# Weighing the values in pairs of groups, every eight units, in an attention and expert kernel on one core

## The chip, the cores and the metric

The kernel runs on one core of one Trainium2 chip. The metric is the device time of one launch in microseconds (us), from the first to the last instruction and the little that lies around them. Lower is better. A core has five engines that run their own instruction streams and meet at semaphores: TensorE (PE, matmuls), VectorE (DVE), ScalarE (ACT), GpSimd (POOL) and SyncE (SP, which here only starts transfers).

## The reference, cut to what matters

The input is 16 images of 128 channels and 1024 tokens. For each image:

```
xs   = layernorm over channels, read as (T=1024, C=128)
q,k,v = xs @ Wq, Wk, Wv                 # 8 heads of 16
att  = softmax(q k^T / 4, over 1024 keys)
out  = concat(att @ v) @ Wproj + bproj
x    = x + out
t    = tokens of x
x    = t + mixture(layernorm(t))        # 16 experts, two per token, 128 -> 512 -> 128
```

Every head needs a 1024 x 1024 table of scores, its row maxima, the exponentials, and the weighing of v by them. The change is in this last step, `att @ v`.

## The kernel before, in words

The program has two parts. The first is attention with the routing of the tokens to experts, image by image; the second passes 272 blocks of tokens through the experts and adds the results up. The change touches only the first.

An image is called a batch `b` and is cut into four stages of 32 units, 128 units in all. A stage is one group of four heads and one half (512) of the queries. In each unit PE does two matmuls side by side on the two halves of its rows. One (`max_unit`, L1279) makes 512 scores for 128 queries, of which VectorE takes the maximum (`take_max`, L858); it runs 45 units ahead (`LEAD`). The other (`score_unit`, L1303) makes the scores of 128 keys for 512 queries, with the maxima already subtracted, and ScalarE exponentiates them into `probs` (`exp_unit`, L714). Each of the two has a ring of three banks of PSUM (`RING = 3`): `max_unit` waits until VectorE has taken the maximum from three units before, and `score_unit` until ScalarE has done the exponential from three units before.

Four units are the four heads of one block of 128 keys, and are called a group. `weigh(b, n)` (L1307) multiplies group n's exponentials by the padded values, and adds into one bank, `ps_pv`. It issues four matmuls, one per head, each into 32 of the bank's 128 rows; in the trace each of them shows as two instructions, so that a group has eight. A stage has eight groups. When the last is in, VectorE divides (`divide`, L883, steps in units 4 to 7 of the next stage): its first step transposes `ps_pv` (L890), and the first group of the next stage waits for that (L1315). `probs` has room for 16 units, and `exp_unit` waits at every fourth unit for the group from 16 units before to be weighed.

The order of all this on PE is written out: in each unit first `max_unit`, then `score_unit`, then a `weigh` if the table `WEIGH_AT` names one for the unit, then the other matmuls of the unit. These prepare the next image (transposes of x in units 1 and 5, projections to q, k and v between units 33 and 54) or end the one before (projection out in units 13 and 17, transposes of tokens in 20 and 22, logits in 36, counts in 77), and once a stage they transpose the row maxima (unit 24 of the stage, L1289). VectorE's order is written out too: `take_max` in each unit, and behind it a step of other work in most units of the first two stages and in some of the others (layernorm statistics L906 and L911, the division, the residual, the routing).

Before, `WEIGH_AT` places group n at unit 4n + 6 of its stage, the first at unit 7, and the last of a stage at unit 2 of the next. A stage's weighs are so at units 2, 7, 10, 14, 18, 22, 26 and 30.

Of the kernel before, what the change touches and what calls it, by code (L numbers as in the profile page):

```python
# [31 lines left out]
NORMS = 14  # L32
BUSY = (3, 4, 5, 6, 7, 18, 19, 20, 21)

WEIGH_AT = [None] * UNITS
for _n in range(-1, UNITS // 4 - 1):
    WEIGH_AT[4 * _n + 6 if _n else 7] = _n

# [54 lines left out]
def metaformer(nc, x, wq, wk, wv, wproj, bproj, wgate, w1, w2, out):  # L95
    ctx = ExitStack()
    with ctx:  # L97
# [1141 lines left out]
        def _(pe):  # L1239
# [67 lines left out]
            def weigh(b, n):  # L1307


                s, i = n // 8, n % 8  # L1310
                g = s % STAGES // 2
                bb = b + s // STAGES
                if i == 0:

                    wait(pe, norm_steps, norms_before(b, s - 1) + 1)  # L1315
                    wait(pe, v_placed, 2 * bb + g + 1)
                wait(pe, exp_done, SLOTS * b + 4 * n + 4)
                for h in range(HG):

                    last = nc.tensor.matmul(ps_pv[32 * h:32 * h + 32, :], v_pad[:, i, HG * g + h, :],  # L1320
                                            probs[:, (4 * n + h) % PRING, :], start=(i == 0), stop=(i == TB - 1),
                                            skip_group_check=True)
                last.then_inc(pv_done, 1)
# [54 lines left out]
            def batch(b, first, last):  # L1378
                freed[0] = (m_copied, STAGES * b + 1)
                for u in range(SLOTS):  # L1380
                    if not (last and u + LEAD >= SLOTS):
                        max_unit(b, u + LEAD)
                    score_unit(b, u)


                    n = WEIGH_AT[u % UNITS]
                    if n is not None and not (first and u // UNITS * 8 + n < 0):
                        weigh(b, u // UNITS * 8 + n)
                    if not last:
                        if u == 1:  # L1390
                            transpose_x(b + 1, 0)
                        if u == 5:
                            transpose_x(b + 1, 1)
                        if u == 33:
                            project_qk(b + 1, 0)
                        if u == 41:
                            project_qk(b + 1, 1)
                        if u == 44:
                            project_qk(b + 1, 2)
                        if u == 48:  # L1400
                            project_qk(b + 1, 3)
                        if u == 51:
                            project_v(b + 1, 0)
                        if u == 54:
                            project_v(b + 1, 1)
                    if not first:
                        if u == 13:
                            project_out(b - 1, 0)
                        if u == 17:
                            project_out(b - 1, 1)  # L1410
                        if u == 20:
                            transpose_tokens(b - 1, 0)
                        if u == 22:
                            transpose_tokens(b - 1, 1)
                        if u == 36:
                            logits(b - 1)
                        if u == 77:
                            count_tokens(b - 1)
                    if u % UNITS == MSLOT and not (last and u > 96):
                        rows_of_maxima(b, u // UNITS + 1)  # L1420
# [3 lines left out]
            for b in range(1, B - 1):  # L1424
                batch(b, False, False)
            batch(B - 1, False, True)
            weigh(B, -1)
            project_out(B - 1, 0)
            project_out(B - 1, 1)
# [95 lines left out]
```

## Time and profile before

| | |
|---|---|
| median of 3 runs | 2415.11 us (2413.58 to 2417.74) |
| the profiled execution | 2417.75 us, span 2416.0 us |
| PE busy | 2132.5 us, 88% |
| DVE busy | 1891.5 us, 78% |
| ACT busy | 1471.8 us, 61% |
| attention part | from about 64 to 1738 us of the span |

A row of the timeline gives the start, the duration, the engine, the line, the operation with its shapes, how many instructions are merged into the row, and in square brackets how long the engine stood idle before it and what released it. A row of windows gives the busy time of each engine in a stretch, the granted clock of PE (1.00 is 2.4 GHz, 0.50 is 1.2 GHz) and the share of the transfers. Ends of matmuls are modelled: the start of the next one tells more than the end of the last.

### The profile page before, as it was taken

How to read it: one execution, taken by the hardware profiler on the slowest of the kernel's cores; microseconds unless marked ns; L12 is line 12 of the kernel's file. 1: busy time of each engine (PE TensorE's matmuls, PEld its weight loads, DVE VectorE, ACT ScalarE, POOL GpSimd, SP SyncE). 2: the span in 40 equal slices, each digit the busy share in tenths (PEclk: the TensorE clock that was granted, in tenths of full speed). 3: DMA queues.
4: the chain of work that ended last, by engine and by line, in shares of the span. 5: the costliest groups of instructions: out<-in, count | busy, mean ns of one | idle time of the engine just before them, and what ended most of it. 6: DMA issues, size and time to landing. Idle time of an engine off the chain costs nothing. (4 is left out here: it accounts for less than half of the span.)

```text
span 2416.0 us, 49467 instructions
## 1 busy us (share of the span) xinstructions
PE 2132.5 (88%) x14610; PEld 1169.3 (48%) x14610; DVE 1891.5 (78%) x4599; ACT 1471.8 (61%) x2881; POOL 1058.3 (44%) x1649
## 2 busy tenths in 40 slices
PE   6999999899999989999998999998829999999953
PEld 3333333333333333333333333333329999999952
DVE  6899998999999899989899998999425555555544
ACT  1677777777777776777777777777604444444410
POOL 3204445344444534444453444443455555555520
PEclk9999999999999999999999999999859999999975
DMA  4223322222332323233232323322152222222258
GB/s 119 46 40 64 66 41 67 40 65 50 67 67 41 67 40 64 51 67 67 40 68 40 66 53 63 58 40 59 65 150 69 69 69 69 70 70 69 70 156 278
DMA packets 134679, 170.39 MB, mean 71 GB/s; under 512 B 31118, under 2 KB 101140, under 8 KB 134450
## 3 DMA queue, kind: packets, MB, share of 16 engines
q1 hardware_dynamic: 117618, 134.24, 26.0%
q0 software_dynamic: 16896, 34.12, 4.0%
q8 instruction: 82, 1.34, 0.2%
q14 instruction: 83, 0.68, 0.1%
HBM read 64.86 MB, written 48.86 MB: 47 GB/s over the span
## 5 line engine op out<-in xcount | busy, mean ns | idle before, releaser
L858 DVE TENSOR_REDUCE sb_m_red<-banks 128x1 f32<-128x512 f32 x2048 | 1325.0, 677 | 154.9 <-PE banks L1279 153.3
L714 ACT ACTIVATE sb_arena_a<-banks 128x512 f32<-128x512 f32 x2048 | 1114.9, 599 | 445.0 <-PE banks L1303 421.6
L1279 PE MATMUL banks<-sb_arena_b 62*128 62x512 f32 x2048 | 815.6, 468 | 105.0 <-DVE sb_m_red L858 92.1
L1303 PE MATMUL banks<-sb_arena_b 64*128 64x512 f32 x2048 | 807.4, 463 | 7.2 <-ACT sb_arena_a L714 7.0
L1279 PEld LDWEIGHTS banks<-sb_arena_b 62*128 62x128 f32 x2048 | 347.1, 188 | 771.4 <-DVE sb_m_red L858 660.7
L1320 PE MATMUL banks<-sb_arena_a,sb_arena_d 128*32 128x512 f32 x4096 | 551.6, 611 | 6.5 <-ACT sb_arena_a L714 0.7
L653 POOL DMA_INDIRECT sorted_rows<-sb_rows,sb_place x256 | 250.5, 978 | 343.9 <-PE banks L1303 314.7
L697 POOL DMA_INDIRECT expert_out<-sb_arena_d x272 | 289.3, 1064 | 236.9 <-DVE sb_arena_d L1182 179.2
L1303 PEld LDWEIGHTS banks<-sb_arena_b 64*128 64x128 f32 x2048 | 338.0, 185 | 28.4 <-ACT sb_arena_a L714 28.1
L1448 PE MATMUL banks<-sb_arena_d,sb_arena_c 128*128 128x128 f32 x2176 | 289.1, 276 | 0.0
L1457 PE MATMUL banks<-sb_arena_c 128*128 128x128 f32 x2176 | 287.7, 275 | 0.0
L834 ACT ACTIVATE sb_arena_c<-banks 128x512 f32<-128x512 f32 x272 | 162.4, 597 | 172.0 <-PE banks L1448 172.0
L1448 PEld LDWEIGHTS banks<-sb_arena_d,sb_arena_c 128*128 128x128 f32 x2176 | 266.1, 193 | 0.0
L1457 PEld LDWEIGHTS banks<-sb_arena_c 128*128 128x128 f32 x2176 | 265.3, 192 | 0.0
L1184 DVE TENSOR_SCALAR sb_arena_d<-banks,sb_arena_d 128x128 f32<-128x128 f32 x272 | 94.8, 348 | 143.0 <-PE banks L1457 141.7
L1171 DVE COPY sb_arena_c<-sb_arena_a 128x512 f32 x272 | 114.8, 422 | 94.6 <-issue 79.4
L827 ACT ACTIVATE sb_arena_d<-banks 128x128 f32<-128x128 f32 x272 | 75.4, 277 | 146.1 <-PE banks L1440 146.1
L1320 PEld LDWEIGHTS banks<-sb_arena_a,sb_arena_d 128*32 128x32 f32 x4096 | 80.9, 108 | 151.9 <-issue 71.2
L553 POOL TENSOR_SCALAR sb_arena_d<-sb_v_st 128x512 f32<-128x512 f32 x32 | 19.6, 614 | 273.3 <-PE banks L1320 256.6
L1174 DVE COPY sb_arena_c<-sb_arena_b 128x512 f32 x272 | 119.4, 439 | 0.0
L1440 PE MATMUL banks<-sb_ident,sb_arena_d 128*128 128x128 f32 x272 | 74.7, 274 | 39.1 <-DMA sb_arena_d<-sorted_rows 39.1
L1259 PE MATMUL banks<-sb_xt,sb_wq_r 128*128 128x512 f32 x128 | 76.1, 677 | 9.8 <-POOL sb_xt L535 7.8
(144 smaller groups left out, 1632.4 us busy)
## 6 DMA issues: line engine op xcount, KB each, us to landing
sb_arena_b<-sb_arena_c SPq DMA_DIRECT2D x768, 64.0 KB, 2.3
sb_arena_d<-sorted_rows SPq DMA_DIRECT2D x272, 66.0 KB, 1.8
sb_arena_a<-expert_out SPq DMA_DIRECT2D x32, 512.0 KB, 5.6
sb_x_in<-in_x_dram SPq DMA_DIRECT2D x16, 512.0 KB, 3.8
sb_res<-in_x_dram SPq DMA_DIRECT2D x16, 512.0 KB, 3.5
sb_x_all<-sb_res SPq DMA_DIRECT2D x16, 512.0 KB, 3.1
out_dram<-sb_arena_a SPq DMA_DIRECT2D x16, 512.0 KB, 3.6
expert_out<-sb_arena_d POOLq DMA_INDIRECT x272, 2.3
```

The costliest lines, as they stand in the source:

```text
L653: nc.gpsimd.indirect_dma_start(out=sorted_rows[:, :], out_offset=bass.IndirectOffsetOnAxis(ap=place[:, k, j:j + 1], axis=0), in_=rows[:, k ...
L697: nc.gpsimd.indirect_dma_start(out=expert_out[:, :], out_offset=bass.IndirectOffsetOnAxis(ap=blk_dest[:, s % WR:s % WR + 1], axis=0), in_= ...
L714: nc.scalar.activation(probs[:, u % PRING, :], ps_score[:, u % RING, :], ACT.Exp, scale=SCALE).then_inc(exp_done, 1)
L834: nc.scalar.activation(hid[:, s % 2, :], ps_h[:, s % 2, :], ACT.Relu).then_inc(hid_done, 1)
L858: nc.vector.tensor_reduce(out=m_red[:, s % 2, at:at + 1], in_=ps_max[:, m % SLOTS % RING, :], axis=AX.X, op=ALU.max).then_inc(max_taken, 1)
L1171: nc.vector.tensor_copy(w1_blk[:, s % WR, :], w1_all[:, bass.ds(e, 1), :].rearrange("p a h -> p (a h)")).then_inc(w1_copied, 1)
L1174: nc.vector.tensor_copy(w2_blk[:, s % WR, :], w2_all[:, bass.ds(e, 1), :, :].rearrange("p a c d -> p (a c d)")).then_inc(w2_copied, 1)
L1279: nc.tensor.matmul(ps_max[:, m % SLOTS % RING, :], qs[rows_of, g, l, half * HALF + t * P:half * HALF + (t + 1) * P], ks[rows_of, g, l, kh ...
L1303: nc.tensor.matmul(ps_score[:, u % RING, :], ks[rows_of, g, l, i * P:(i + 1) * P], qs[rows_of, g, l, half * HALF:(half + 1) * HALF], start ...
L1320: last = nc.tensor.matmul(ps_pv[32 * h:32 * h + 32, :], v_pad[:, i, HG * g + h, :], probs[:, (4 * n + h) % PRING, :], start=(i == 0), stop ...
L1448: last = nc.tensor.matmul(ps_h[:, s % 2, c * P:(c + 1) * P], w1_blk[:, s % WR, c * P:(c + 1) * P], blk_xt[:, s % 2, :], start=True, stop=True)
L1457: last = nc.tensor.matmul(ps_o[:, s % WR, 0:P], hid[:, s % 2, c * P:(c + 1) * P], w2_blk[:, s % WR, c * P:(c + 1) * P], start=(c == 0), st ...
```

## The change

Groups 0 and 1, 2 and 3, 4 and 5, 6 and 7 of a stage are weighed together, one behind the other, at the place that the second of them had: units 10, 18 and 26 of their stage, and unit 2 of the next. The second of a pair stays where it was, and the first comes four units later (the first group of a stage three). Behind the last image both groups of the last pair stand after the loop. The number of instructions is the same on every engine.

```diff
-WEIGH_AT = [None] * UNITS
-for _n in range(-1, UNITS // 4 - 1):
-    WEIGH_AT[4 * _n + 6 if _n else 7] = _n
+
+WEIGH_AT = [()] * UNITS
+for _n in range(-2, UNITS // 4 - 2, 2):
+    WEIGH_AT[4 * _n + 10] = (_n, _n + 1)
...
-                    n = WEIGH_AT[u % UNITS]
-                    if n is not None and not (first and u // UNITS * 8 + n < 0):
-                        weigh(b, u // UNITS * 8 + n)
+                    for n in WEIGH_AT[u % UNITS]:
+                        if not (first and u // UNITS * 8 + n < 0):
+                            weigh(b, u // UNITS * 8 + n)
...
             batch(B - 1, False, True)
+            weigh(B, -2)
             weigh(B, -1)
```

The order on PE changes alike in every stage. The first place is units 78 to 83 of a batch, in its third stage; L1279 is `max_unit`, L1303 `score_unit`, L1320 `weigh`. Before:

```order
L1279 MATMUL banks<-sb_arena_b 128x512
L1303 MATMUL banks<-sb_arena_b 128x512
L1320 MATMUL banks<-sb_arena_a,sb_arena_d 32x512 x4
L1279 MATMUL banks<-sb_arena_b 128x512
L1303 MATMUL banks<-sb_arena_b 128x512
L1279 MATMUL banks<-sb_arena_b 128x512
L1303 MATMUL banks<-sb_arena_b 128x512
L1279 MATMUL banks<-sb_arena_b 128x512
L1303 MATMUL banks<-sb_arena_b 128x512
L1279 MATMUL banks<-sb_arena_b 128x512
L1303 MATMUL banks<-sb_arena_b 128x512
L1320 MATMUL banks<-sb_arena_a,sb_arena_d 32x512 x4
```

The same units after the change, on PE, where each line number is higher by one:

```order
L1280 MATMUL banks<-sb_arena_b 128x512
L1304 MATMUL banks<-sb_arena_b 128x512
L1280 MATMUL banks<-sb_arena_b 128x512
L1304 MATMUL banks<-sb_arena_b 128x512
L1280 MATMUL banks<-sb_arena_b 128x512
L1304 MATMUL banks<-sb_arena_b 128x512
L1280 MATMUL banks<-sb_arena_b 128x512
L1304 MATMUL banks<-sb_arena_b 128x512
L1280 MATMUL banks<-sb_arena_b 128x512
L1304 MATMUL banks<-sb_arena_b 128x512
L1321 MATMUL banks<-sb_arena_a,sb_arena_d 32x512 x8
```

The weigh behind the first pair of matmuls has moved behind the fifth, so that eight weighing matmuls of the program (sixteen in the trace) stand in a row.

The second place is PE in units 17 to 19 of a batch, where the projection out (L1329) lies in front of a weigh. Before:

```order
L1279 MATMUL banks<-sb_arena_b 128x512
L1303 MATMUL banks<-sb_arena_b 128x512
L1329 MATMUL banks<-sb_wp_sb,sb_arena_c 128x128 x4
L1279 MATMUL banks<-sb_arena_b 128x512
L1303 MATMUL banks<-sb_arena_b 128x512
L1320 MATMUL banks<-sb_arena_a,sb_arena_d 32x512 x4
L1279 MATMUL banks<-sb_arena_b 128x512
L1303 MATMUL banks<-sb_arena_b 128x512
```

And after, on PE, in the same units:

```order
L1280 MATMUL banks<-sb_arena_b 128x512
L1304 MATMUL banks<-sb_arena_b 128x512
L1330 MATMUL banks<-sb_wp_sb,sb_arena_c 128x128 x4
L1280 MATMUL banks<-sb_arena_b 128x512
L1304 MATMUL banks<-sb_arena_b 128x512
L1321 MATMUL banks<-sb_arena_a,sb_arena_d 32x512 x8
L1280 MATMUL banks<-sb_arena_b 128x512
L1304 MATMUL banks<-sb_arena_b 128x512
```

Between the projection and the two weighs there is still one unit alone; the weigh that stood at unit 14 is now here.

The third place is PE at the end of the last image, before (the last `score_unit`s, and the projection out behind them):

```order
L1320 MATMUL banks<-sb_arena_a,sb_arena_d 32x512 x4
L1303 MATMUL banks<-sb_arena_b 128x512 x4
L1320 MATMUL banks<-sb_arena_a,sb_arena_d 32x512 x4
L1303 MATMUL banks<-sb_arena_b 128x512
L1320 MATMUL banks<-sb_arena_a,sb_arena_d 32x512 x4
L1329 MATMUL banks<-sb_wp_sb,sb_arena_c 128x128 x8
```

And after, on PE:

```order
L1304 MATMUL banks<-sb_arena_b 128x512 x8
L1321 MATMUL banks<-sb_arena_a,sb_arena_d 32x512 x8
L1304 MATMUL banks<-sb_arena_b 128x512 x5
L1321 MATMUL banks<-sb_arena_a,sb_arena_d 32x512 x8
L1330 MATMUL banks<-sb_wp_sb,sb_arena_c 128x128 x8
```

The weigh that stood in front of the last unit is now behind it, with the last one.

## Rows read from the trace of the kernel before

**Rows 1.** The page: busy time, share of the span and instructions of each engine.

```profile
PE 2132.5 (88%) x14610; PEld 1169.3 (48%) x14610; DVE 1891.5 (78%) x4599; ACT 1471.8 (61%) x2881; POOL 1058.3 (44%) x1649
```

**Rows 2.** The page, costliest groups: shapes and count | busy, mean ns | idle before.

```profile
L858 DVE TENSOR_REDUCE sb_m_red<-banks 128x1 f32<-128x512 f32 x2048 | 1325.0, 677 | 154.9 <-PE banks L1279 153.3
```

**Rows 3.** Windows of one batch, stages 1, 2, 3, 0: PE, PEld, DVE, ACT, POOL.

```profile
618.88:648.27 29.39, 26.89 (x166) 10.79 (x166) 26.01 (x61) 20.73 (x40) 12.77 (x18) 1.00 0.12 28
648.27:671.80 23.53, 21.44 (x150) 7.92 (x148) 21.53 (x44) 18.66 (x37) 12.87 (x39) 1.00 0.36 62
671.80:695.54 23.74, 21.72 (x142) 8.13 (x140) 21.64 (x41) 17.98 (x35) 8.24 (x10) 1.00 0.13 33
695.54:723.76 28.22, 25.81 (x166) 10.94 (x164) 26.83 (x74) 19.67 (x37) 13.94 (x22) 1.00 0.52 104
```

**Rows 4.** Timeline of PE in stage 3, one period of four units.

```profile
680.45 0.49 PE L1279 MATMUL banks<-sb_arena_b 62*128 62x512 f32 x1 [0.30 <-DVE sb_m_red L858]
...
680.88 1.07 PE L1320 MATMUL banks<-sb_arena_a,sb_arena_d 128*32 128x512 f32 x8
681.87 0.50 PE L1279 MATMUL banks<-sb_arena_b 62*128 62x512 f32 x1
...
682.21 0.62 PE L1279 MATMUL banks<-sb_arena_b 62*128 62x512 f32 x2
...
683.15 0.50 PE L1279 MATMUL banks<-sb_arena_b 62*128 62x512 f32 x1 [0.31 <-DVE sb_m_red L858]
```

**Rows 5.** Timeline of DVE in the same period.

```profile
679.71 2.48 DVE L858 TENSOR_REDUCE sb_m_red<-banks 128x1 f32<-128x512 f32 x4 [0.21 <-PE banks L1279]
682.40 0.69 DVE L858 TENSOR_REDUCE sb_m_red<-banks 128x1 f32<-128x512 f32 x1 [0.22 <-PE banks L1279]
```

**Rows 6.** Timeline of PE, one weigh, cut at 684.01 and at 684.04.

```profile
683.58 0.64 PE L1320 MATMUL banks<-sb_arena_a,sb_arena_d 128*32 128x512 f32 x4
683.58 1.04 PE L1320 MATMUL banks<-sb_arena_a,sb_arena_d 128*32 128x512 f32 x5
```

**Rows 7.** Timeline of PE, a weigh with a projection to v behind it.

```profile
845.72 0.61 PE L1279 MATMUL banks<-sb_arena_b 62*128 62x512 f32 x2
...
846.26 1.06 PE L1320 MATMUL banks<-sb_arena_a,sb_arena_d 128*32 128x512 f32 x8
847.26 1.16 PE L1265 MATMUL banks<-sb_wv_sb,sb_xt 128*128 128x128 f32 x8
848.35 0.49 PE L1279 MATMUL banks<-sb_arena_b 62*128 62x512 f32 x1
```

**Rows 8.** Timeline of DVE beside it.

```profile
845.91 0.69 DVE L858 TENSOR_REDUCE sb_m_red<-banks 128x1 f32<-128x512 f32 x1 [0.74 <-PE banks L1279]
...
848.88 0.69 DVE L858 TENSOR_REDUCE sb_m_red<-banks 128x1 f32<-128x512 f32 x1 [0.73 <-PE banks L1279]
```

**Rows 9.** Timeline of DVE from the division of stage 3 to unit 3.

```profile
674.63 0.70 DVE L900 STREAM_TRANSPOSE sb_arena_c<-sb_arena_c 128x512 f32<-128x512 f32 x1
675.25 4.24 DVE L858 TENSOR_REDUCE sb_m_red<-banks 128x1 f32<-128x512 f32 x7
...
694.33 1.29 DVE L858 TENSOR_REDUCE sb_m_red<-banks 128x1 f32<-128x512 f32 x2 [0.73 <-PE banks L1279]
```

**Rows 10.** Timeline of PE at units 1 and 2 behind that stage.

```profile
691.78 0.66 PE L1251 MATMUL banks<-sb_ident,sb_x_in 128*128 128x128 f32 x4
692.37 0.50 PE L1279 MATMUL banks<-sb_arena_b 62*128 62x512 f32 x1
...
692.80 1.07 PE L1320 MATMUL banks<-sb_arena_a,sb_arena_d 128*32 128x512 f32 x8
```

**Rows 11.** Timeline of ACT in the last stage, where no maxima are left.

```profile
1733.65 2.06 ACT L714 ACTIVATE sb_arena_a<-banks 128x512 f32<-128x512 f32 x4 [0.55 <-PE banks L1303]
```

**Rows 12.** Window of two us behind the logits of one batch.

```profile
832.00:834.00 2.00, 2.00 (x12) 0.50 (x4) 1.93 (x6) 0.69 (x2) 1.92 (x5) 0.50 0.60 238
```

**Rows 13.** Timeline of PE, the weigh in it.

```profile
831.50 1.93 PE L1320 MATMUL banks<-sb_arena_a,sb_arena_d 128*32 128x512 f32 x8
```

## The prediction

> **What bounds the kernel now.** I read four views, from wide to narrow. The page's busy shares come first [rows 1]: PE is the busiest engine with 88%, VectorE has 78%, and neither is full. The groups by line say who holds whom [rows 2]: VectorE's 2048 maxima take 1325 us, and nearly all of VectorE's idle time in front of them, 153.3 us, is spent waiting for `max_unit` on PE. Then the windows, one for each stage of a batch from one division to the next [rows 3]: VectorE is busy for 26.01 of 29.39 us, 21.53 of 23.53, 21.64 of 23.74 and 26.83 of 28.22. So it is idle for 3.38 + 2.00 + 2.10 + 1.39 = 8.87 us in a batch of 104.88. What VectorE has to do does not change here, so the time of a batch grows or shrinks by what this idle time does. That is the quantity to predict.
>
> Last comes the timeline of a stretch in stage 3 where nothing else runs, with PE [rows 4] beside VectorE [rows 5]. The reader is to see a closed loop with a period of four units. VectorE starts a maximum at 679.71. PE gets that bank back and starts the fourth `max_unit` at 680.45, 0.74 later, after standing idle for 0.30. The weigh starts 0.43 later, at 680.88; the next `max_unit` 0.99 later, at 681.87; and VectorE can take it 0.53 later, at 682.40. The sum is 2.69 us. VectorE by itself would need four starts of 0.597 (2.48 for four, of which the last counts its full 0.69), which is 2.39. The ring of three banks is therefore just too short for one weigh: VectorE has emptied it 0.21 to 0.22 us before PE delivers again. PE in turn waits 0.30 us once in each round. Both wait, and the loop is the bound.
>
> **The change part by part.** It removes no instruction. In each eight units it takes away one break in the flow of `max_unit`s and makes the other break about twice as long. The ring stays at three banks.
>
> The length of the double break. A weigh is two rounds of four matmuls that run side by side. The second round's first matmul starts between 684.01 and 684.04, where the first round's started at 683.58 [rows 6], so a round costs about 0.45. The second weigh of a pair then adds two more rounds, 0.90, to the 0.99 of the first: 1.89. No two weighs stand behind each other in this trace, so I bound the addition: 0.84, if a round costs only the 0.42 by which its end moves (from 0.64 behind the start of the first weigh to 1.06 or 1.07), and 0.99, if the second weigh costs what the first does. I take 0.90, the nearest by rows, since it rests on starts.
>
> The period of eight units. Behind a break three `max_unit`s fill the ring, and the fourth starts 0.74 behind the first maximum; numbers five to eight follow at VectorE's pace of 0.597. Then come 0.43, the pair of weighs with 1.89, and 0.53: 0.74 + 4 x 0.597 + 0.43 + 1.89 + 0.53 = 5.98, against 2 x 2.69 = 5.38. A pair costs 0.60 us (0.54 to 0.69 by the bounds). Seen from VectorE: when the last `max_unit` before the break starts, VectorE has work for 3 x 0.597 + 0.69 - 0.74 = 1.74, and its next maximum comes after 0.43 + 1.89 + 0.53 = 2.85, so it is idle for 1.11 behind each pair, where it is now idle twice for 0.21.
>
> The trace has nearly this break already: a weigh with a projection to v behind it, from 846.26 to 848.35, is 2.09 long [rows 7], and VectorE, which had begun the first of three maxima at 845.91, stands idle for 0.73 in spite of small steps of other work [rows 8]. That is the row that convinces me most.
>
> With 256 pairs the plain price is 256 x 0.60 = 154 us. Two things beside it change the sum: other work of VectorE in the four units before a pair shortens the idle time, and other matmuls of PE in front of a pair lengthen it. By stages, in idle time of VectorE:
> - Stage 3, from its division on: at unit 10 the transposition L900 holds VectorE for 0.62 more (674.63 to 675.25) [rows 9], which leaves 1.11 - 0.62 = 0.49; units 18 and 26 give 1.11 each. At unit 2 behind it x is transposed in unit 1: PE spends 0.59 + 0.43 more in front of the weigh [rows 10], VectorE has one maximum of 0.60 more: 1.11 + 0.42 = 1.53 (now 0.73 at 694.33 [rows 9]). Together 4.24 instead of 2.10.
> - Stage 2: VectorE is busy beyond its 32 maxima for 21.53 - 19.2 = 2.3 us, nearly all of it before unit 10. I put 0.6 there, 1.1 at each of the three other pairs, and 0.2 behind the counts: 4.1 instead of 2.00.
> - Stage 1: other work of VectorE is 26.01 - 19.2 = 6.8, or 0.21 a unit. In front of unit 10 stands a projection to q. I put 1.1, 0.7, 0.9 and 0.55 behind the pairs, and 3.0 behind logits, projections and row maxima, most of what is there now: 6.25 instead of 3.38.
> - Stage 0: other work is 7.6 or 0.24 a unit. I put nothing at unit 10, where the same L900 and three statistics lie, 0.5, 0.9 and 1.1 behind the other pairs, and 0.8 elsewhere: 3.3 instead of 1.39.
>
> The sum is 17.9 instead of 8.87, or 9.0 a batch. Each idle spell that goes gives up 0.09 of overlap between two maxima (0.69 against 0.597), and three or four go: 8.7. Over 16 batches this is 140 us. Stages 0 and 1 are estimates from averages, and I keep half of their 4.8 us a batch as doubt, 38 us either way.
>
> What costs nothing, and why. The wait of a stage's first group for L890 goes, but at unit 7 VectorE has the steps of the division to do and PE waits for it there anyway. The ring of `probs`: the group that comes four units later is weighed at unit 4n + 10, and the exponential that needs its place is that of unit 4n + 16, so six units lie between. The division reads `ps_pv` in unit 4, behind the pair of unit 2 as before. `place_v` on GpSimd waits 0.9 us longer, with tens of units to go before its values are used. SyncE's stacking is released by units and slows with them. In the last stage and a half no maxima are left, and the loop runs over ScalarE, which shows 0.55 idle per weigh [rows 11]. Its four exponentials start (2.06 - 0.60)/3 = 0.49 apart and the period is 2.60, so a pair costs 0.65 + 4 x 0.49 + 0.42 + 1.89 + 0.53 = 5.45 against 5.20, only 0.25: about 2 us less for five pairs. Behind the last unit one weigh more remains, of which the wait for the last exponential covers most: nothing.
>
> So 140 - 2 = 138. The profiled execution took 2417.75 (span 2416.0 and 1.75 around it): 2417.75 + 138 = 2555.8. It lies 2.64 above the median of the runs, so I predict 2553.
>
> A row speaks for the change as well. A weigh starts 0.43 behind the pair of matmuls in front of it, where a next pair of matmuls follows after 0.34 (681.87 to 682.21 [rows 4]), and a weigh is left 0.54 behind the start of its second round, not 0.45: 0.09 on either side. "TensorEngine Tiling (Array Packing)" in the Trainium skill says under "Key Properties" that changing the tiling mode drains the TensorE; the trace agrees with these 0.09. If PE alone were the bound, half of 512 changes would go, in and out: 256 x 0.18 = 46 us less. That is the third rival.
>
> **The rivals.**
> 1. Only stages 2 and 3 pay. VectorE's other work in stages 0 and 1 would cover the longer breaks. For it: 0.21 to 0.24 a unit is there. Against it: rows 8 show 0.73 with such work. It gives (2.14 + 2.1) x 16 = 68: about 2483.
> 2. PE's clock falls. Behind the logits it was at 0.50 (1.2 GHz) from 832 to 834 [rows 12], after 16 narrow matmuls, and the weigh there took 1.93 instead of 1.06 [rows 13]. With the change PE waits in five units of eight in a row. If the clock fell on one pair in each stage, that pair would take 1.89 more: 64 x 1.89 = 121 on top, about 2674; if only behind the logits of the batches that keep it now, 10 to 20 more, inside my range. Against it: single units at 0.6 us, four in a row, leave the clock at 1.00 in stage 3 today [rows 3]. The section "Why this matters for your kernels" of "TensorE: Matmul & The Clock Gate" in the Trainium skill says that gaps between bursts of matmuls bring the clock back down; the gaps here are 0.3 us each, and no run yet shows what many of them do.
> 3. Faster. PE is the bound after all, the longer breaks hide in the ring, and the saved changes count: 2415 - 46 = 2369. It decides if VectorE's idle time behind a pair stays under 0.42, twice that of today. For it: PE's 88%. Against it: PE's own 0.30 us of waiting in each round.
> 4. Nothing moves: VectorE's idle behind a pair is just the two it replaces, 0.42: 2415.
>
> **How the numbers follow.** Forecast 80%, with its own range of 2510 to 2590 (123 to 158 by the bounds, and 38 of doubt, not all at once). Rival 1 has 8%, rival 2 6%, rival 3 3%, rival 4 3%. The range for 8 in 10 is 2495 to 2600: it takes in the tails of the forecast and part of rival 1. A measurement of this kernel tells 0.2%, some 5 us, from no change: faster 3%, same 3%, slower 94%.
>
> **What would show it.** In the windows from one division to the next VectorE's busy time stays and its idle time rises, most in stages 2 and 3, each to about 4. In stage 3 PE starts two weighs 0.99 and 0.90 long, the next `max_unit` 1.9 behind the first, and VectorE shows one idle of 1.1 in eight units, while PE's idle of 0.30 appears at four or five units in a row instead of one. ScalarE's wait for scores grows by the same. The prediction is wrong if VectorE's idle behind a plain pair is under 0.7, if the second weigh takes less than 0.84 or more than 0.99, or if rows at 0.50 of the clock appear away from the logits.

## The result and the profile after

The changed kernel takes 2690.09 us (median of 8 runs, 2686.95 to 2693.89), the kernel before, run beside it, 2416.41. The ratio is 1.1134 [1.1122, 1.1146], 274 us slower. Forecast were 138 us more and at most 184. The sign was right and the size was not: half of the loss had no term in the sum.

The page of the changed kernel: its span, its busy times, PE's granted clock in 40 slices, and VectorE's maxima.

```profile
span 2689.4 us, 49467 instructions
...
PE 2291.1 (85%) x14610; PEld 1229.6 (46%) x14610; DVE 1898.8 (71%) x4599; ACT 1477.1 (55%) x2881; POOL 1058.5 (39%) x1649
...
PEclk9998998989898999889898989998895999999985
...
L859 DVE TENSOR_REDUCE sb_m_red<-banks 128x1 f32<-128x512 f32 x2048 | 1321.7, 678 | 419.0 <-PE banks L1280 416.0
```

Two things stand in it. VectorE is busy for only 7.3 us more than before, and its wait for `max_unit` has gone from 153.3 [rows 2] to 416.0 us: +262.7 of the 273.4 by which the span grew. So the quantity that the prediction chose holds nearly the whole loss. But PE, which issues the same 14610 instructions as in [rows 1], is busy for 158.6 us more. The clock row says why: eights are scattered over the first 29 slices. In the attention part PE spends 303.5 us more at a granted clock of 0.50 than before (324 against 20.5), and half of that is 152.

The windows of one image, stages 1, 2, 3 and 0, each from one division to the next (length, then busy times and counts of PE, PEld, DVE, ACT and POOL, the granted clock, the transfers' share and GB/s):

```profile
708.62:744.89 36.27, 31.70 (x166) 12.21 (x166) 26.77 (x61) 20.61 (x40) 11.54 (x16) 0.86 0.09 21
744.89:770.43 25.54, 22.13 (x150) 8.65 (x148) 21.43 (x44) 18.91 (x37) 13.38 (x39) 1.00 0.34 58
770.43:797.63 27.20, 23.92 (x142) 9.00 (x140) 21.39 (x41) 18.03 (x35) 8.03 (x10) 0.94 0.12 29
797.63:831.49 33.86, 28.43 (x166) 11.80 (x164) 26.94 (x74) 19.84 (x37) 14.85 (x24) 0.90 0.47 87
```

Beside [rows 3], stage 2 is the one with the clock at 1.00, and it is 2.01 longer, where 2.1 were forecast. The other three have clocks of 0.86 to 0.94 and are 6.88, 3.46 and 5.64 longer, where 2.9, 2.1 and 1.9 were forecast.

Inside stage 3, PE's first two pairs of weighs of the stage (units 10 and 18), rows of the timeline:

```profile
771.76 0.50 PE L1280 MATMUL banks<-sb_arena_b 62*128 62x512 f32 x1 [0.70 <-DVE sb_m_red L859]
...
772.47 0.50 PE L1280 MATMUL banks<-sb_arena_b 62*128 62x512 f32 x1 [0.20 <-DVE sb_m_red L859]
...
773.39 0.79 PE L1280 MATMUL banks<-sb_arena_b 62*128 62x512 f32 x1 [0.42 <-DVE sb_m_red L859]
...
774.11 3.20 PE L1321 MATMUL banks<-sb_arena_a,sb_arena_d 128*32 128x512 f32 x16
777.25 0.50 PE L1280 MATMUL banks<-sb_arena_b 62*128 62x512 f32 x1
...
778.52 0.50 PE L1280 MATMUL banks<-sb_arena_b 62*128 62x512 f32 x1 [0.30 <-DVE sb_m_red L859]
...
781.34 1.92 PE L1321 MATMUL banks<-sb_arena_a,sb_arena_d 128*32 128x512 f32 x16
783.19 0.50 PE L1280 MATMUL banks<-sb_arena_b 62*128 62x512 f32 x1
```

The second pair runs from 781.34 to 783.19: 1.85, where 1.89 were forecast. The first pair is the same work and lasts from 774.11 to 777.25, 3.14. Four windows around the two pairs:

```profile
769.00:773.00 4.00, 2.67 (x14) 0.93 (x10) 3.78 (x8) 3.15 (x6) 1.92 (x2) 1.00 0.09 31
774.00:777.00 3.00, 3.00 (x18) 0.59 (x16) 1.73 (x3) 0.60 (x1) 0.00 (x0) 0.54 0.00 0
777.30:781.30 4.00, 3.31 (x20) 1.36 (x16) 3.52 (x6) 3.48 (x7) 1.92 (x2) 1.00 0.05 17
781.30:783.20 1.90, 1.90 (x20) 0.43 (x18) 1.35 (x3) 0.77 (x2) 0.00 (x0) 1.00 0.11 36
```

Ahead of the first pair PE was busy for 2.67 of 4.00 us: it stood waiting for VectorE, which had the steps of the division between its maxima. Then the clock fell from 1.00 to 0.50 (1.2 GHz), 0.8 us before the pair began. Ahead of the second PE was busy for 3.31 of 4.00 us, and the clock stayed.

The kernel before has a weigh in this stretch. This is its window at the same place, from 1.43 us before the division's first step (671.80) on; PE is busy for 3.43 of 4.00 us:

```profile
670.37:674.37 4.00, 3.43 (x22) 1.09 (x18) 3.78 (x8) 2.80 (x6) 2.33 (x3) 1.00 0.14 48
```

The thin stretch does not decide alone. This is the same place in stage 2 of this image, in the changed kernel:

```profile
743.46:747.46 4.00, 2.65 (x14) 0.94 (x10) 3.77 (x8) 3.15 (x6) 2.91 (x2) 1.00 0.41 67
```

And rows of PE's timeline with the first pair of that stage, and with the pair of unit 2 of stage 3 in the image before:

```profile
748.28 1.92 PE L1321 MATMUL banks<-sb_arena_a,sb_arena_d 128*32 128x512 f32 x16
750.14 0.50 PE L1280 MATMUL banks<-sb_arena_b 62*128 62x512 f32 x1
...
644.13 3.34 PE L1321 MATMUL banks<-sb_arena_a,sb_arena_d 128*32 128x512 f32 x16
647.40 0.50 PE L1280 MATMUL banks<-sb_arena_b 62*128 62x512 f32 x1
```

In stage 2 PE was busy for 2.65 of 4.00 us, as little as ahead of the pair that fell, and the pair took 1.86 at full clock. The last fall lay 5.7 us before that pair. At unit 2 of stage 3 units in the plain rhythm of 0.60 us lie ahead, PE was busy for 3.35 of 4.00 us, and the pair took 3.27: the clock fell.

VectorE beside it:

```profile
773.88 1.84 DVE L859 TENSOR_REDUCE sb_m_red<-banks 128x1 f32<-128x512 f32 x3
777.78 4.87 DVE L859 TENSOR_REDUCE sb_m_red<-banks 128x1 f32<-128x512 f32 x8 [2.05 <-PE banks L1280]
783.73 0.69 DVE L859 TENSOR_REDUCE sb_m_red<-banks 128x1 f32<-128x512 f32 x1 [1.07 <-PE banks L1280]
...
789.94 4.88 DVE L859 TENSOR_REDUCE sb_m_red<-banks 128x1 f32<-128x512 f32 x8 [1.09 <-PE banks L1280]
...
796.42 1.29 DVE L859 TENSOR_REDUCE sb_m_red<-banks 128x1 f32<-128x512 f32 x2 [1.59 <-PE banks L1280]
```

Forecast for the four pairs of this stage were 0.49, 1.11, 1.11 and 1.53. Three came as 1.07, 1.09 and 1.59. The first came as 2.05, because of the clock.

Over the attention part the trace counts 77 such falls, before 6 (at the logits), and 324 us at 0.50, before 20.5. They recur in nearly every image at the same places: at the pairs of unit 10 of stage 0 (in 13 images), unit 26 of stage 0 (14), unit 10 of stage 1 (15, in 14 of them twice as long), unit 2 of stage 2 (13), and unit 2 or 10 of stage 3 (15). That is five a batch. No other pair falls regularly: the next pair after a fall keeps its clock. The longest that PE stood idle at once in the 5 us ahead of any of the 77 falls is 0.97 us. Unit 10 of stage 1 lies behind the logits, where the 6 falls of before are too; PE was busy there for about 3.5 of the 4 us ahead.

### The profile page after: what moved, and what is told of

It is laid out like the page before. It is cut to its first block and busy times, and to the rows that moved or that the text cites. A ratio compares the mean times of both kernels' runs of the same rounds, so it can differ in the third digit from the quotient of the medians.

```text
span 2689.4 us, 49467 instructions
## 1 busy us (share of the span) xinstructions
PE 2291.1 (85%) x14610; PEld 1229.6 (46%) x14610; DVE 1898.8 (71%) x4599; ACT 1477.1 (55%) x2881; POOL 1058.5 (39%) x1649
## 5 line engine op out<-in xcount | busy, mean ns | idle before, releaser
L859 DVE TENSOR_REDUCE sb_m_red<-banks 128x1 f32<-128x512 f32 x2048 | 1321.7, 678 | 419.0 <-PE banks L1280 416.0
L1280 PE MATMUL banks<-sb_arena_b 62*128 62x512 f32 x2048 | 877.7, 487 | 201.9 <-DVE sb_m_red L859 178.7
L1304 PE MATMUL banks<-sb_arena_b 64*128 64x512 f32 x2048 | 866.0, 480 | 2.6 <-ACT sb_arena_a L715 2.6
L1280 PEld LDWEIGHTS banks<-sb_arena_b 62*128 62x128 f32 x2048 | 365.6, 193 | 843.8 <-DVE sb_m_red L859 631.4
L1321 PE MATMUL banks<-sb_arena_a,sb_arena_d 128*32 128x512 f32 x4096 | 591.1, 703 | 0.0
L1304 PEld LDWEIGHTS banks<-sb_arena_b 64*128 64x128 f32 x2048 | 358.1, 191 | 21.0 <-ACT sb_arena_a L715 14.4
L1321 PEld LDWEIGHTS banks<-sb_arena_a,sb_arena_d 128*32 128x32 f32 x4096 | 119.1, 122 | 285.8 <-issue 189.0
L1260 PE MATMUL banks<-sb_xt,sb_wq_r 128*128 128x512 f32 x128 | 90.0, 792 | 13.9 <-POOL sb_xt L536 7.9
```

The costliest lines, as they stand in the source:

```text
L859: nc.vector.tensor_reduce(out=m_red[:, s % 2, at:at + 1], in_=ps_max[:, m % SLOTS % RING, :], axis=AX.X, op=ALU.max).then_inc(max_taken, 1)
L1280: nc.tensor.matmul(ps_max[:, m % SLOTS % RING, :], qs[rows_of, g, l, half * HALF + t * P:half * HALF + (t + 1) * P], ks[rows_of, g, l, kh ...
L1304: nc.tensor.matmul(ps_score[:, u % RING, :], ks[rows_of, g, l, i * P:(i + 1) * P], qs[rows_of, g, l, half * HALF:(half + 1) * HALF], start ...
```

## The experiments

Two causes were to be told apart and sized: the longer break that the ring of three cannot cover (the forecast's own term), and the falling clock (the prediction's second rival). The medians over the images in between, worked out from the starts of the division's first step, say what each run did to a stage. "Low" is the time at 0.50 in the attention part.

```
                    time us  ratio   stage 1  stage 2  stage 3  stage 0  falls  low us
before              2416     1       29.41    23.52    23.76    28.22      6     20.5
after               2690     1.1134  36.26    25.55    27.20    33.86     77    324
e1 repeated, 4 of 8 2639     1.0937  32.81    27.38    27.62    31.69     32    109
e8 repeated, table  2591     1.0727  32.28    25.55    25.64    30.80     21     78.5
e2 stages 2, 3 only 2535     1.0493  29.94    28.18    25.62    28.21     38    181
e3 two units apart  2477     1.0266  30.64    24.02    24.86    28.93     12     58
e7 half weighs      2398     0.9931  29.79    22.59    22.64    28.23     17     61
```

**e1: PE kept busier.** The changed kernel, in which `score_unit`'s matmul is issued twice in four units of eight, where PE waits. The second writes the same scores to the same place.

```diff
+                if u % 8 in (6, 7, 0, 1):
+                    nc.tensor.matmul(ps_score[:, u % RING, :], ks[rows_of, g, l, i * P:(i + 1) * P],
+                                     qs[rows_of, g, l, half * HALF:(half + 1) * HALF], start=True, stop=True)
```

> The changed kernel, with score_unit's matmul issued a second time (same operands, same bank) in the units u % 8 = 6, 7, 0, 1, where PE stands idle for about 0.3 us before each max_unit. Theory A: of the 274 us that the change cost, about 140 are the longer break (0.6 us for each of 256 pairs), and the rest is PE at the granted clock of 0.50, which falls in the slow stretch before a pair and makes the pair last twice as long. With more work in that stretch the clock stays at 1.00 and the time is 2545 to 2580, mean granted clock over 0.95. Rival B: the rest is the other matmuls and waits of stages 0 and 1, not the clock: the extra matmuls change nothing or cost, 2680 to 2740.

Measured: 2638.82 us, ratio 1.0937 [1.0921, 1.0954]. It is 51 us faster than the changed kernel although PE has 1024 matmuls more, and has 32 falls instead of 77. It misses its range: 32 falls remain, and where PE was not short of work the repeats themselves cost time. A stage 2 of this run with a fall:

```profile
721.00:748.39 27.39, 26.03 (x167) 10.90 (x164) 21.42 (x44) 19.15 (x37) 13.37 (x39) 0.94 0.32 54
```

VectorE's busy time is that of the changed kernel (21.42 against 21.43), the clock is 0.94, and stage 2, whose pair of unit 10 kept its clock in the changed kernel, now has a fall there. Without a fall stage 2 takes 26.1, against 25.54 without repeats: some 0.5 is the repeats' own price.

**e2: pairs in stages 2 and 3 alone.** The groups of stages 0 and 1 are weighed where they were before.

```diff
+PAIRED = (2, 3)
...
+                    now, prev = (PAIR_AT if k in PAIRED else SINGLE_AT), (PAIR_AT if (k - 1) % 4 in PAIRED else SINGLE_AT)
```

> Pairs only for the groups of stages 2 and 3, single weighs as before in stages 0 and 1. Theory A: stages 2 and 3 cost 2.0 and 1.9 us a batch by the break, 62 us together, and up to 30 more where the clock falls on their pairs: 2478 to 2510; stages 0 and 1 are as long as before (about 28.2 and 29.4). Rival B, that the loss comes from stages 0 and 1 and their other matmuls, gives the same 2478 without any fall of the clock, so the stage lengths decide less than the clock rows do.

Measured: 2534.52 us, 1.0493 [1.0477, 1.0509], 24 us above the upper end. Stages 2, 3 and 0 of one image:

```profile
685.05:713.05 28.00, 25.03 (x150) 9.38 (x148) 21.42 (x44) 18.80 (x37) 13.07 (x39) 0.88 0.31 52
713.05:738.69 25.64, 22.34 (x142) 8.73 (x140) 21.39 (x41) 18.04 (x35) 8.03 (x10) 1.00 0.12 31
738.69:766.90 28.21, 25.77 (x166) 10.94 (x164) 26.84 (x74) 19.68 (x37) 13.96 (x22) 1.00 0.53 104
```

Stage 0 has its 28.22 again, and stage 1 in the images without a fall its 29.4, so the loss is local to the stage where the pairs stand. Stage 3 takes 25.64 at a clock of 1.00, 1.90 more than in [rows 3]. The pair of unit 10 of stage 2, which never falls in the changed kernel, now does, in most images for twice as long as in a single fall, and the stage takes 28.00, 2.46 more than the 25.54 without. In the changed kernel a fall at unit 2 lies ahead of this pair in 13 images, in e2 in none. So a place that is safe in one order is not in another: it depends on what PE did before.

**e3: the first of a pair two units earlier.** The groups come at 4n + 8 and 4n + 10, so no two weighs stand behind each other.

```diff
-    WEIGH_AT[4 * _n + 10] = (_n, _n + 1)
+    WEIGH_AT[4 * _n + 8] = (_n,)
+    WEIGH_AT[4 * _n + 10] = (_n + 1,)
```

> The first group of a pair is weighed two units earlier (units 8, 16, 24 and 0), so that two units lie between the two weighs. Theory A: VectorE's idle time behind the second weigh is about 0.43 and behind the first 0.21, 0.64 in eight units where before has 0.42: 0.2 us a pair, 51 us, 2467, if the clock stays up; 2480 to 2540 if it still falls. Rival B (eight-unit rhythm itself costs, however the weighs lie): near 2690.

Measured: 2477.28 us, 1.0266 [1.0251, 1.0282], near the figure for a clock that stays (2467); 12 falls instead of 77. Two breaks of the old length, two units apart instead of four, cost 1.10 in stage 3 and 0.50 in stage 2, where the double break costs 1.9 and 2.0. The breaks' length and spacing is what the ring pays for, also without a changed clock.

**e4: the same repeats in the kernel before**, in units 37 and 38, behind its logits, where its 6 falls are.

```diff
+                if u in (37, 38):
...
```

> The kernel before, with score_unit's matmul issued twice in units 37 and 38, behind the logits, where the granted clock fell to 0.50 in 6 of 16 batches. Theory A: more work there keeps the clock up and takes away about 1.07 us in each of these: 2410, 0.25% faster. Rival B: the narrow matmuls of the logits set the clock, and the two extra matmuls change nothing (2416) or cost a few us (2420).

Measured: 2414.02 us, 1.0000 [0.9991, 1.0009]: nothing. Five falls remain, at units 38 to 42. The logits' narrow matmuls lie ahead of these units, and the repeats come too late or are too few. The forecast gain was wrong.

**e5 and e6: a ring of two.** If the break's length against the ring is what costs, a ring of two must make each break cost more in single weighs (e5), and a pair must then add little to it (e6). Both have repeats against falls, in the unit after a weigh in e5 and in five of eight units in e6.

```diff
+MRING = 2
...
-                wait(pe, max_taken, SLOTS * b + ring_free(m))
-                nc.tensor.matmul(ps_max[:, m % SLOTS % RING, :],
+                wait(pe, max_taken, SLOTS * b + m - MRING + 1)
+                nc.tensor.matmul(ps_max[:, m % SLOTS % MRING, :],
```

> The kernel before with a ring of two banks instead of three for the maxima, and score_unit's matmul issued twice in units u % 4 = 1 to keep the clock up. Theory A (the ring decides): the loop of four units becomes 0.74 + 2 x 0.597 + 0.43 + 0.99 + 0.53 = 3.88 less the one pace that the smaller ring takes away, that is 3.29 instead of 2.69; with VectorE's other work covering part of it 2640 to 2720. Clean stretches of stage 3 show 3.29 for four units.

> The changed kernel (pairs) with the same ring of two banks, and the extra matmuls in u % 8 = 5, 6, 7, 0, 1. Theory A: the loop of eight units is 0.74 + 5 x 0.597 + 0.43 + 1.85 + 0.53 = 6.54 against 2 x 3.29 = 6.58, so with this ring a pair costs nothing: stages 2 and 3 without a fall of the clock are as long as in the run with single weighs and a ring of two, within 0.5 us, where with a ring of three they are 2.0 and 1.9 longer. Rival B (pairs cost by themselves, whatever the ring): longer by about 2 us again.

Measured: e5 2707.49 us, 1.1207 [1.1181, 1.1233], as expected; e6 2939.31 us, 1.2177 [1.2156, 1.2197]. Eight units of a plain stretch in e5, from the first `max_unit` behind one weigh:

```profile
791.72 0.50 PE L1280 MATMUL banks<-sb_arena_b 62*128 62x512 f32 x1
...
794.03 1.06 PE L1324 MATMUL banks<-sb_arena_a,sb_arena_d 128*32 128x512 f32 x8
795.03 0.50 PE L1280 MATMUL banks<-sb_arena_b 62*128 62x512 f32 x1
...
798.33 0.50 PE L1280 MATMUL banks<-sb_arena_b 62*128 62x512 f32 x1
```

and in e6:

```profile
877.26 0.50 PE L1281 MATMUL banks<-sb_arena_b 62*128 62x512 f32 x1
...
882.13 1.92 PE L1325 MATMUL banks<-sb_arena_a,sb_arena_d 128*32 128x512 f32 x16
883.98 0.50 PE L1281 MATMUL banks<-sb_arena_b 62*128 62x512 f32 x1
```

The periods are 6.61 and 6.72 us, so a pair adds 0.11, where with the ring of three it adds 0.57 (5.95 in e8 below, against 5.38): with two banks VectorE is idle behind a single weigh already, and two singles cost about what a pair does. In a plain stretch the ring's arithmetic holds. On whole stages it was not decided: e6 has 54 falls and no stage 2 or 3 without one, and its stage 0, in the images without a fall, takes 34.94 against 32.33 in e5. That is 2.6 more, as much as with three banks. It was not expected. That VectorE's other work covers two short breaks better than one long one would explain it, but no run shows it. The repeats are a rival: e6 has 12 more of them in a stage, and PE is busy in its stage 0 for 31.06 us against 28.62.

**e7 and e8: the pairs with weighs of half the length, and with whole ones.** Both are the changed kernel with a table of repeats made from its falls. e7 leaves out half of the weighing: all groups but the first of a stage weigh 256 of the 512 queries.

```diff
+FILL = {32 * s + u: n for s in range(4) for u, n in ((6, 2), (7, 2), (8, 3), (9, 2))}
+FILL.update({u: 1 for u in (62, 63, 64, 65)})
+FILL.update({24: 3, 37: 1, 38: 3, 39: 3, 40: 3, 41: 2})
...
+                for _ in range(FILL.get(u, 0)):
...
```

In e7 beside it:

```diff
+                w = HALF if i == 0 else HALF // 2
...
-                    last = nc.tensor.matmul(ps_pv[32 * h:32 * h + 32, :], v_pad[:, i, HG * g + h, :],
-                                            probs[:, (4 * n + h) % PRING, :], start=(i == 0), stop=(i == TB - 1),
+                    last = nc.tensor.matmul(ps_pv[32 * h:32 * h + 32, 0:w], v_pad[:, i, HG * g + h, :],
+                                            probs[:, (4 * n + h) % PRING, 0:w], start=(i == 0), stop=(i == TB - 1),
```

> The changed kernel with weighs of half the columns (256 of 512) in all groups but the first of each stage: it leaves out half of the weighing, so that a pair lasts as long as one weigh before, 0.99 (1.44 where the first group is in it). Extra matmuls keep the clock up as in the next run. Theory A: the loop of eight units is 0.74 + 4 x 0.597 + 0.43 + 0.99 + 0.53 = 5.08, less than the 5.38 of before: 2360 to 2410, faster than before, as the length of the break is what costs. Rival B (pairing or the four units' delay of the first group costs): 2480 or more.

> The changed kernel with score_unit's matmul issued up to three times more in the units where PE stood idle longest in front of those pairs on which the clock fell (units 6 to 9 of each stage, 24, 37 to 41, 62 to 65 of a batch), and none where it had cost time in the first such run. Theory A: nearly all falls go (under 15 of 77), mean granted clock over 0.955, and what is left is the longer break, 9.6 us a batch: 2555 to 2590. Rival B: the falls are not set by what PE does in front of the pair: falls and time stay, 2640 or more.

Measured: e7 2397.67 us, 0.9931 [0.9915, 0.9948], in its range. A pair of halves makes a break as long as one whole weigh:

```profile
640.08 1.07 PE L1328 MATMUL banks<-sb_arena_a,sb_arena_d 128*32 128x256 f32 x16
641.08 0.50 PE L1283 MATMUL banks<-sb_arena_b 62*128 62x512 f32 x1
```

It starts 1.00 before the next `max_unit`, and comes half as often: stages 2 and 3 take 22.59 and 22.64, 0.9 and 1.1 less than before. So it is not the placing in pairs that costs, it is the length of the break. (e7 also takes half of the weighing off PE; it shows that the placing is free, not what a pair of whole weighs would cost.)

e8 takes 2590.76 us, 1.0727 [1.0705, 1.0749], just above its upper end of 2590, with 21 falls where under 15 were expected. It is 99 us faster than the changed kernel, with 736 matmul instructions more on PE. Its windows of one image:

```profile
680.14:712.41 32.27, 29.07 (x183) 13.48 (x184) 26.69 (x62) 20.82 (x40) 11.54 (x16) 1.00 0.10 24
712.41:737.93 25.52, 23.34 (x160) 9.97 (x158) 21.44 (x44) 18.88 (x37) 13.33 (x39) 1.00 0.34 58
737.93:763.56 25.63, 23.51 (x151) 9.89 (x149) 21.40 (x41) 18.04 (x35) 8.03 (x10) 1.00 0.12 31
763.56:795.89 32.33, 28.71 (x178) 13.17 (x176) 26.93 (x74) 19.81 (x37) 16.34 (x27) 0.95 0.46 91
```

Three stages are at a clock of 1.00, and each is within 0.3 us of the forecast stage (32.26, 25.63 and 25.88). VectorE in its stage 3, from the division on:

```profile
740.76 0.70 DVE L904 STREAM_TRANSPOSE sb_arena_c<-sb_arena_c 128x512 f32<-128x512 f32 x1
741.38 1.85 DVE L862 TENSOR_REDUCE sb_m_red<-banks 128x1 f32<-128x512 f32 x3
743.71 4.88 DVE L862 TENSOR_REDUCE sb_m_red<-banks 128x1 f32<-128x512 f32 x8 [0.48 <-PE banks L1283]
749.66 0.69 DVE L862 TENSOR_REDUCE sb_m_red<-banks 128x1 f32<-128x512 f32 x1 [1.08 <-PE banks L1283]
...
755.87 4.88 DVE L862 TENSOR_REDUCE sb_m_red<-banks 128x1 f32<-128x512 f32 x8 [1.08 <-PE banks L1283]
762.35 1.29 DVE L862 TENSOR_REDUCE sb_m_red<-banks 128x1 f32<-128x512 f32 x2 [1.60 <-PE banks L1283]
```

0.48, 1.08, 1.08 and 1.60, in sum 4.24, against the forecast's 0.49, 1.11, 1.11 and 1.53, in sum 4.24. From one maximum behind a break to the next, 743.71 to 749.66, are 5.95 us for eight units, where 5.98 were forecast. This is the run that sizes the two causes. It also shows by place that the repeats hold the clock up. Where they stand ahead of a pair, its falls are gone or nearly so: from 13 to 0 at unit 10 of stage 0, from 14 to 0 at unit 26, from 15 to 2 around unit 10 of stage 1, from 13 to 1 at unit 2 of stage 2, from 9 to 0 at unit 10 of stage 3. Of the 21 that remain, 13 are where none stand ahead: at unit 2 of stage 1 and units 2 and 18 of stage 3.

**e9 and e10: the opposite of the change.** The kernel before with each weigh cut into two halves of 256 queries, two units apart, so that a break is shorter than the ring. In both, part of the first group of each stage does not reach the sum. In e10 the last half of a stage comes a unit earlier and the first group's two halves stand a unit apart.

```diff
-    WEIGH_AT[4 * _n + 6 if _n else 7] = _n
+    for _part, _u in enumerate((4 * _n + 6, 4 * _n + 8) if _n else (7, 7)):
+        WEIGH_AT[_u % UNITS] += ((_n - 8 * (_u // UNITS), _part),)
```

> The opposite of the change, on the kernel before: each weigh is cut into two halves by columns (256 each), the first at the place of before (unit 4n + 6), the second two units later; the first group of a stage stays whole at unit 7. A break is then 0.54 instead of 0.99. Theory A (the length of the break against the ring): 0.43 + 0.54 + 0.53 = 1.50 is less than the 1.74 of work that VectorE has in the ring, so its idle time of 0.21 behind each weigh goes, and VectorE paces plain stretches with 2.39 per four units instead of 2.69: 2330 to 2390 in all, as PE has 0.19 more to do for each of 450 cuts. Rival B (what counts on PE is the number of changes between kinds of matmuls): 450 more cost 80 us, 2440 to 2500.

> As the run before it, but the second half of a stage's last group comes one unit earlier (unit 3 of the next stage, so that the division in unit 4 never waits for it), and the first group is cut too (units 7 and 8). Theory A: within 10 us of that run, lower if the division waited there; rival B: another 10 us more than it for 64 more cuts.

Measured: e9 2422.01 us, 1.0036 [1.0022, 1.0050], and e10 2435.23 us, 1.0082 [1.0068, 1.0096]. Both miss; e10 is 13 us above e9, near the 10 more of its rival. VectorE in stage 3 of e9:

```profile
677.14 7.23 DVE L859 TENSOR_REDUCE sb_m_red<-banks 128x1 f32<-128x512 f32 x12
```

Twelve maxima in a row without a gap, where [rows 5] has one idle in each four: the break has gone, and stage 3 takes 22.94 instead of 23.76. But stage 1 takes 30.76 instead of 29.41, and PE shows why:

```profile
618.99:649.72 30.73, 29.07 (x236) 12.81 (x235) 26.54 (x62) 20.55 (x40) 11.62 (x17) 1.00 0.11 27
...
673.68:696.59 22.91, 22.13 (x201) 8.76 (x200) 21.52 (x40) 18.40 (x34) 7.51 (x9) 1.00 0.14 35
```

PE is busy for 29.07 of 30.73 us in stage 1, where it was 26.89 of 29.39 [rows 3]. It is not the number of instructions: in e7 two halves one behind the other take 1.00, as one whole weigh does. What is left is that there are twice as many changes to the narrow matmuls and back, and in the stages with projections PE becomes the bound.

**e11 and e12: halves in stages 2 and 3 alone**, for ten groups; e12 also has the last group of stage 3 at unit 3 of the next image, where e11 has it at unit 2. The edit is that of e12; in e11 the third line has 6 in place of 7.

```diff
+HALVES = (19, 20, 21, 22, 25, 26, 27, 28, 29, 30)
...
+    if _n == 31:
+        _u = 4 * _n + 7
+    for _part, _v in ((0, _u), (1, _u + 2)) if _n in HALVES else ((2, _u),):
+        WEIGH_AT[_v % SLOTS] += ((_n - 32 * (_v // SLOTS), _part),)
```

> Weighs cut into two halves of 256 columns, two units apart, only where PE has time left: groups 3 to 6 of stage 2 and 1 to 6 of stage 3; all others whole and where they were before, the first of each stage too. Theory A: stage 3 is 0.8 us shorter as in the run with halves everywhere, the late part of stage 2 about 0.5, stages 0 and 1 as before: 16 x 1.2 = 19 less, 2392 to 2405. Rival B (a cut costs on PE what it saves on VectorE): 2411 to 2420.

> The same, and the last group of stage 3 is weighed in unit 3 of the next batch instead of unit 2, one unit further from the transposition of x in unit 1 and nearer to that in unit 5. Theory A: VectorE's idle times of 0.34 and 0.73 in units 2 and 3 shrink by 0.3 to 0.6 a batch: 5 to 10 less than the run before it. Rival: the break only moves next to the other transposition: within 3 us of it.

Measured: e11 2413.04 us, 0.9996 [0.9987, 1.0005], no change where 9 to 22 us were expected: stage 3 is 0.42 shorter by the medians and stage 2 is 0.35 longer; e12 2407.42 us, 0.9973 [0.9962, 0.9984], 5.6 less than e11, as expected. Stages 2 and 3 of e12:

```profile
644.02:667.86 23.84, 22.29 (x182) 8.53 (x180) 21.72 (x43) 18.91 (x37) 13.09 (x39) 1.00 0.36 61
667.86:690.84 22.98, 22.11 (x188) 8.62 (x186) 21.50 (x41) 18.28 (x35) 7.46 (x10) 1.00 0.15 36
```

Stage 3 gains 0.76 against [rows 3], stage 2 loses 0.31. Of the versions that leave nothing out, e12 is the only one that is faster than the kernel before, by 0.27%.

## Why the prediction was wrong in size

- **The break's length: right.** 1.85 in the changed kernel (781.34 to 783.19), forecast 1.89. The second weigh of a pair costs 0.86, against 0.99 for the first and a forecast of 0.90. The difference of 0.13 agrees with the rule of "TensorEngine Tiling (Array Packing)", "Key Properties", in the Trainium skill, that changing the tiling mode drains TensorE: between the two weighs of a pair nothing changes.
- **The period and VectorE's idle time behind a plain pair: right.** 5.95 against 5.98, and 1.07 to 1.09 against 1.11.
- **The sum over the stages: right in sum, with stage 0 too small and stage 1 right partly by luck.** Stages without a fall are longer than before by 2.03 (stage 2) and 1.88 (stage 3), forecast 2.1 and 2.14. Stages 1 and 0 without a fall stand in e8 alone, whose repeats are in them: 2.87 and 2.58, forecast 2.9 and 1.9. Stage 0 was one of the two estimated from averages. In sum 9.36 a batch, or 150 us for 16, against 140. The length of stage 1 came out right for a reason that the prediction did not have: in e8 VectorE is idle there for 32.27 - 26.69 = 5.58, where 6.25 were forecast, and is busy for 0.68 more than in [rows 3], where the forecast held its work fixed.
- **What costs nothing: right.** No new wait shows: VectorE's wait for `max_unit` holds 262.7 of 273.4 us.
- **Rival 2, the clock: the step that failed.** It had 6%, and its price, one fall in each stage, gave 2674. There are five falls a batch, some of double length, each costs less than priced, and the time was 2690; that the two lie near each other is in part luck. The forecast put this term at nothing away from the logits. The prediction's own sign of being wrong, rows at 0.50 away from the logits, is what the trace shows. The argument against it was that "single units at 0.6 us, four in a row, leave the clock at 1.00 in stage 3 today". That is a plain stretch, and it was taken for all stretches. In the plain stretches the clock mostly stays (777.30 to 781.30 above), though at unit 2 of stage 3 it fell in 7 images behind such units. Most of the falls come where VectorE is slower than 0.6 a unit, because the division, the routing or the row maxima lie between its maxima: there PE, which before had a weigh in the stretch, now waits in unit after unit, 0.70, 0.20 and 0.42 in the rows above. The change took away the weighs that kept it busy, and e8, which gives PE other work at these places, takes nearly all of their falls away. Which of such stretches falls is not decided by this alone, as stage 2 shows, and stays open. The place behind the logits, 15 falls of which 14 are of double length, was priced at 10 to 20 us inside the range; by stage 1's 3.98 us for three falls' worth of low time (below) it is some 40, an estimate. The rule that the prediction cited (the Trainium skill, "TensorE: Matmul & The Clock Gate", "Why this matters for your kernels": gaps between bursts of matmuls bring the clock back down) pointed the rival's way. It speaks of longer gaps than any here; the trace agrees with its direction, and shows falls ahead of which no single gap is over 0.97 us.
- **What a fall costs: less than priced.** The prediction priced 1.89. Stages of the same run with and without a fall differ by 1.58 (stage 3, 27.20 against 25.62) and 1.62 (stage 2, 27.16 against 25.54); the stages 1 and 0 of the changed kernel, against those of e8, give 3.98 for three falls' worth of low time and 3.06 for two. VectorE's ring and idle time absorb a part.

The two causes in one view: VectorE's wait for `max_unit`, from the groups by line. In e8:

```profile
L862 DVE TENSOR_REDUCE sb_m_red<-banks 128x1 f32<-128x512 f32 x2048 | 1322.9, 679 | 321.2 <-PE banks L1283 318.5
```

That wait is 153.3 before, 318.5 with 21 falls, 416.0 with 77. Between the last two, 97.5 us for 56 falls (some of double length) make 1.7 a fall. With this price the 15 falls that e8 has more than before take 26 of its 165, which leaves 139 us for the ring alone: the forecast's 140. By the same price the changed kernel's other 124 us are its 71 additional falls; 18 of its 77 are of double length. The 139 lies nearer to 140 than this working is good for: it takes the price as the same in both runs, counts a double fall as one, and leaves the repeats' own price in.

What stays open: the repeats are work of their own, and 21 falls remain in e8, so the ring's part was not measured by itself but rests on stages and images without a fall. What makes one thin stretch fall and another not was not found. e6's stage 0 was not explained.

## What to carry to other kernels

When work is moved out of a stretch, ask what TensorE does there without it: if it then waits a little in every unit, its clock can fall for the next long stretch of matmuls, and the price is that of the matmuls behind, not of the waits. Look for such stretches first where the partner engine is slowest; most of the falls came there, some in the plain loop. A break in a producer's flow is hidden by the ring up to the ring's length and then costs its whole excess, so two breaks of half the length are cheaper than one, until the changes between kinds of matmuls make the producer the bound.

## What was not expected of the hardware

- The clock fell in stretches in which PE never stood idle for long: single waits of 0.20 to 0.70 us in the stretch shown, 0.97 at most ahead of any of the 77 falls, and PE busy for 2.67 of 4.00 us. The pair of weighs behind took 3.14 instead of 1.85. With the same waits in stage 2 it did not fall.
- Matmuls issued a second time, whose results change nothing, made the program faster: 736 more instructions on PE in e8 and 99 us less. In the kernel before, where few falls are, repeats at two units did nothing (e4).
- Cutting a weigh in two by columns costs PE more than the columns say. A half has eight instructions, as a whole one has. In e9 it starts every 1.24 us, once in two units, where a whole one took 2.69 in four with VectorE's idle time in it: PE's own pace for four units is 2.48 then, slower than VectorE's 2.39 by itself, so in a long plain stretch PE is now the bound.
